# Two units of the last layer side by side in 64-row tiles, and all stores of x on ScalarE's queue

## The edit

In 30 of the 48 pairs of units, pairs 2 to 11 (of the groups 0 to 3) and 24 to 43 (of the groups 8 to 14), each matmul of 128 rows becomes matmuls on the lower or the upper 64 rows of TensorE, written in turns. The lower half makes its part of one unit while the upper makes its part of the other, then they change over; two pairs go together, and the banks are taken by pairs out of six (`ps_o` and `ps_h`) and not singly out of four. The product of the low part of `w2` with the 64 channels is made once for a unit, in one half of the rows alone (`y_upper` is a copy of the high part for the upper rows). That makes 5 + 4 steps of two half matmuls for two units in place of ten matmuls. The low part of the 64 channels goes from VectorE to GpSimd, except in groups 0 and 8, and the instructions that make the high parts go from two to four in a group. All stores of x leave SyncE's queue for ScalarE's, whose program waits for the sums before each; the last group is stored in five pieces and not six. GpSimd's sums for the corner take the two tiles of a pair one after the other, without `diff`. Some splits of x and of y have other places.

```diff
+ROW_PAIRS = ((2, 12), (24, 44))
+PAIR_BANKED = ((0, 12), (24, 48))
+PAIRS_OF_FIRST = 12
 HALF = KC // 2
+LAST_STORES = ((0, 2), (2, 3), (3, 4), (4, 5), (5, 6))
...
+STORES_IN_A = {LATE_TILE // 2: 3, LATE_TILE // 2 + 2: 4, LATE_TILE // 2 + 4: 5}
...
+        def o_bank(u):
+
+            if within(u // 2, PAIR_BANKED):
+                turn = u // 2 + 2 * (u // 2 < PAIRS_OF_FIRST)
+                return (ps_o + ps_h)[2 * (turn % 3) + u % 2]
+            return ps_o[u % O_BANKS]
...
-            store_group(0)
-            for b in range(1, ALL_GROUPS - X_SLOTS):
-                store(b, 0, HALF)
-                reload(X_SLOTS + b - 1)
-                store(b, HALF, KC)
-            reload(ALL_GROUPS - 1)
-            for c in range(len(CHUNKS) - 1):
+            for g in range(X_SLOTS, ALL_GROUPS):
+                reload(g, 0)
+                reload(g, 1)
+            for c in range(len(CHUNKS)):
                 read_cols(1, c)
-            read_cols(1, len(CHUNKS) - 1)
-            store(6, 0, HALF)
-            store(6, HALF, KC)
-            for b in range(7, ALL_GROUPS - 1):
-                store_group(b)
-            for k in range(KC):
-                store(ALL_GROUPS - 1, k, k + 1)
...
+            def wait_for_banks(u):
...
+                else:
+                    pe.wait_ge(s_add, 2 * (p - 3) + 2)
+
+            def row_products(u, upper):
+
+                b, k = divmod(u, KC)
+                own, c = slice(DR * upper, DR * (upper + 1)), slice(k * P, (k + 1) * P)
+                rest = y_rest[own, b % 2, :, :, :, :].rearrange("p t w v n -> p (t w v n)")
+                hi, lo = (part[own, b % 2, :, :, :].rearrange("p t w n -> p (t w n)") for part in (y_hi, y_lo))
+                steps = [(w2_hi[own, 1, c], rest), (w2_hi[own, 0, c], hi), (w2_lo[own, 0, c], hi), (w2_hi[own, 0, c], lo)]
+                if u % 2 == 0 and not upper:
+                    steps.insert(1, (w2_lo[own, 1, c], rest))
+                if u % 2 == 1 and upper:
+                    steps.insert(1, (w2_lo[own, 1, c], y_upper[own, b % 2, :, :, :, :].rearrange("p t w v n -> p (t w v n)")))
+                return steps
+
+            def row_half(p, second):
+
+                b, k = divmod(2 * p, KC)
+                units = (2 * p + 1, 2 * p) if second else (2 * p, 2 * p + 1)
+                if second:
+                    for half in s_row:
+                        pe.wait_ge(half, row_pairs_up_to(p))
+                if not second:
+                    wait_for_banks(2 * p)
+                    if k == 0:
+                        pe.wait_ge(s_yrest_hi, 2 * (b + 1))
+                        wait_for_rest(b)
+                count = HALF + 1 if second else HALF + 2
+                for step in range(count):
+                    if not second and k == 0 and step == 2:
+                        pe.wait_ge(s_yhi, y_parts_before(b + 1))
+                    if not second and k == 0 and step == count - 1:
+                        pe.wait_ge(s_ylo, y_parts_before(b + 1))
+                    for upper in range(2):
+                        w, y = row_products(units[upper], upper)[step]
+                        ins = nc.tensor.matmul(o_bank(units[upper])[:], w, y, start=step == 0 and not second, stop=step == count - 1 and second,
+                                               tile_position=(DR * upper, 0))
+                        if step == count - 1:
+                            ins.then_inc(s_o if second else s_row[upper], 1)
+
+            def row_quartet(p):
+                row_half(p, False)
+                row_half(p + 1, False)
+                row_half(p, True)
+                row_half(p + 1, True)
...
+                        p = (KC * n + k) // 2
+                        if within(p, ROW_PAIRS):
+                            if p % 2 == 0 and k % 2 == 0:
+                                row_quartet(p)
+                            continue
...
+            def store(b, first, end):
+                act.wait_ge(s_add, KC * b + end)
+                s = b % X_SLOTS
+                act.dma_start(out[b, :, :, first:end, :].rearrange("p t k n -> p t (k n)"),
+                              x[:, s, :, first:end, :].rearrange("p t k n -> p t (k n)")).then_inc(s_out[s], 16)
...
-                for v in range(2):
-                    own = slice(v * DR, (v + 1) * DR)
-                    ins = nc.scalar.activation(y_rest[own, b % 2, :, :, v, :], y_of(cols_rest, g)[own], ACT.Abs)
-                ins.then_inc(s_yrest_hi, 1)
+                lower, upper = slice(0, DR), slice(DR, P)
+                nc.scalar.activation(y_rest[lower, b % 2, :, :, v, :], y_of(cols_rest, g)[(lower, upper)[v]], ACT.Abs)
+                nc.scalar.activation(y_upper[upper, b % 2, :, :, 1 - v, :], y_of(cols_rest, g)[(upper, lower)[v]], ACT.Abs).then_inc(s_yrest_hi, 1)
...
+                    if n == GROUPS - 1 and not second:
+                        store(n - 1, 0, HALF)
+                        store(n - 1, HALF, KC)
+                    elif n == GROUPS - 1:
+                        store(n, 0, HALF)
+                    elif n != GROUPS - 2:
+                        if n > 0 and n - 1 not in STORES_IN_A.values() and n != LATE_STEP:
+                            store(n - 1, HALF, KC)
+                        if n < ALL_GROUPS - 1:
+                            store(n, 0, HALF)
+            for first, end in LAST_STORES:
+                store(ALL_GROUPS - 1, first, end)
...
-                        if k == min(n, 1) and n in SPLIT_IN_B:
-                            split_y(SPLIT_IN_B[n])
-                        if k >= HALF and n == LATE_STEP:
-                            split_x(LATE_TILES[k - HALF])
+                        if k == min(n, 1) and n in SPLIT_IN_B and n not in SPLIT_FIRST and n != LATE_STEP:
+                            split_main(SPLIT_IN_B[n])
+                        for t in LATE_AFTER.get((n, k), ()):
+                            split_x(t)
...
+            def split_rest(b, pairs):
+                pool.wait_ge(s_acc, pairs)
+                for v in range(2):
+                    own = slice(v * DR, (v + 1) * DR)
+                    pool.wait_ge(s_yrest_hi, 2 * b + 1 + v)
+                    if b > 1 or v:
+                        pool.wait_ge(s_yrest, 2 * (b - b // GROUPS - 1) + v)
+                    nc.gpsimd.tensor_tensor(y_rest[DR:P, b % 2, :, :, v, :], y_of(cols_rest, b % GROUPS)[own],
+                                            (y_rest, y_upper)[v][own, b % 2, :, :, v, :].bitcast(F32), ALU.subtract).then_inc(s_yrest, 1)
```

More of the change, by code:

```diff
@@ L68 @@
 LATE_TILES = [LATE_TILE, LATE_TILE + 1, LATE_TILE + 2]
+LATE_AFTER = {(LATE_STEP, 1): LATE_TILES[:2], (LATE_STEP, KC - 1): LATE_TILES[2:], (LATE_STEP + 1, KC - 1): [LATE_TILE + 6]}
 HALVED = 4
@@ L81, in x_splits @@
     return t + 1 + min(t + 1, HALVED)
+DELAYED = {LATE_TILE // 2: [LATE_TILE + 3], LATE_TILE // 2 + 1: [LATE_TILE + 4, LATE_TILE + 5], LATE_TILE // 2 + 2: [LATE_TILE + 7, LATE_TILE + 8]}
+IN_B4 = LATE_TILE + 6
 def tiles_in(a):
+    if a in DELAYED:
+        return DELAYED[a]
     return [t for t in (2 * a + 3, 2 * a + 4) if HALVED <= t < 2 * ALL_PAIRS and t not in LATE_TILES]
@@ L91 @@
 UNITS_AFTER_Y = (0, UNITS_BEFORE_Y)
-BLOCKS_FIRST = (0, 2, 3)
+BLOCKS_FIRST = (0, 1, 2)
 REST_AFTER = (6, 7)
-REST_IN_A, MAIN_IN_A = {24: 7}, {25: 7}
+STORES_IN_A = {LATE_TILE // 2: 3, LATE_TILE // 2 + 2: 4, LATE_TILE // 2 + 4: 5}
+REST_IN_A, MAIN_IN_A = {24: 7, 25: 7}, {26: 7}
 SPLIT_IN_B = {b: b + 1 for b in range(ALL_GROUPS - 1) if b not in (6, GROUPS - 1)}
+SPLIT_FIRST = (2, 8, 10, 12, 14)
 LO_IN_B = {0: PAIRS + 3, 4: 21, 5: 23}
@@ L200, in lowpass_kernel @@
         s_yrest = sem("y_rest_ready")
+        s_yrest_y = sem("y_rest_of_first_group_ready")
         s_o = sem("out_unit_done")
+        s_row = [sem(f"{half}_row_products_done") for half in ("lower", "upper")]
         s_add = sem("out_unit_added")
@@ L219, in y_bank_of, with within, row_pairs_up_to @@
             return (cols_rest if rest else cols)[:, 4 * m:4 * (m + 1), :], int(rest)
+        def within(p, ranges):
+            return any(first <= p < end for first, end in ranges)
+        def row_pairs_up_to(p):
+            return sum(min(p + 1, end) - first for first, end in ROW_PAIRS if p >= first)
+        def o_bank(u):
[3 more added lines that the diff above has]
+            return ps_o[u % O_BANKS]
         def y_parts(b):
@@ L234, in load, with reload @@
                              xt[g, :, tiles, :, :].rearrange("p t k n -> p (t k n)")).then_inc(s_x[a % (2 * X_SLOTS)], 16)
[L236 to L242, removed]
-                store(b, 0, HALF)
-                store(b, HALF, KC)
-            def reload(g):
+            def reload(g, pair):
                 sp.wait_ge(s_out[g % X_SLOTS], 2 * 16)
-                load(2 * g)
-                load(2 * g + 1)
+                load(2 * g + pair)
             def read_cols(i, c):
@@ L256, in read_cols @@
                     sp.wait_ge(s_ylo, y_parts_before(GROUPS * i))
```

(142 more changed lines are left out.)

8 lines of the change are left out of this document (4 added, 4 removed).

## What the kernel has to compute

```python
def fft_low(x):                      # 64 x 64 pixels, 192 channels
    fft = fftshift(fft2(x, norm='forward')) * mask     # 32 x 32 low frequencies kept
    return abs(ifft2(ifftshift(fft), norm='forward').real)

xs = einsum('bhwc,dc->bhwd', x, W1) + b1               # 768 -> 192
xs = gelu(xs, approximate=False)
xs = fft_low(xs)
xs = einsum('bhwd,cd->bhwc', xs, W2) + b2              # 192 -> 768
return x + xs                                          # x: 16 x 64 x 64 x 768, float32
```

## Baseline

| | |
|---|---|
| time, median of 3 (lowest to highest) | 284.22 us (283.86 to 289.81) |
| profiled execution | 282.99 us, span of its slowest core 281.2 us |
| spans of the eight cores | 277.7 to 281.2 us, granted clock 0.997 to 1.000 |
| TensorE busy | 269.4 us (96%) |
| VectorE busy | 232.1 us (83%) |
| ScalarE busy | 133.7 us (48%) |
| GpSimd busy | 56.4 us (20%) |
| chain that ended last | TensorE 68%, VectorE 14%, DMA 9%, issue 3% |

### Its profile

The page is one execution under the profiler, slowest core; times in us unless marked ns, Lnnn a source line. Parts: engine busy times, 40 slices in busy tenths (PEclk is TensorE's granted clock), DMA queues, the critical chain, the costliest instruction groups (busy, mean ns, idle before and its releaser), DMA issues.

```text
span 281.2 us, 4396 instructions; the slowest of 8 cores (277.7 to 281.2 us)
## 1 busy us (share of the span) xinstructions
PE 269.4 (96%) x1559; PEld 242.7 (86%) x1559; DVE 232.1 (83%) x410; ACT 133.7 (48%) x251; POOL 56.4 (20%) x74
## 2 busy tenths in 40 slices
PE   7699999999999899999999999999999999999994
PEld 5598999999999897887989899999889888888882
DVE  3489999999997587988997979996668888888873
ACT  4457766787664583225544537774017522222200
POOL 0005332867435100000221102443100000000000
PEclk9999999999999999999999999999999999999998
DMA  7999999999895400778999978697695276666667
GB/s 172 247 306 288 329 290 256 286 321 220 229 253 144 102 0 22 272 249 293 348 289 309 331 226 328 211 232 181 138 244 202 77 259 225 224 222 228 224 222 228
DMA packets 51557, 64.85 MB, mean 231 GB/s; under 512 B 10832, under 2 KB 47056, under 8 KB 51536
## 3 DMA queue, kind: packets, MB, share of 16 engines
q1 hardware_dynamic: 42832, 58.29, 70.2%
q10 hardware_dynamic: 8704, 6.29, 7.4%
HBM read 33.12 MB, written 31.46 MB: 230 GB/s over the span
## 4 chain that ended last, share of the span: by engine, by line
PE 68%; DVE 14%; DMA 9%; issue 3%; ACT 2%; POOL 1%; SPq 1%; ACTq 0%; DVEq 0%
PE ps_h L325 12%; PE ps_o L404 8%; PE ps_o L412 8%; PE ps_o L405 8%; PE ps_o L413 8%; PE ps_o L386 8%; PE ps_o L420 8%; DVE xlo L585 6%; PE ps_h L326 5%; DMA x<-w1t_dram 3%; DVE hid_lo L606 3%; DMA x<-xt_dram 3%; DMA rows<-filt 2%; DVE hid L596 2%; DVE hid L600 2%
## 5 line engine op out<-in xcount | busy, mean ns | idle before, releaser
L325 PE MATMUL ps_h<-w1s,xhi 128*128 128x384 f32 x360 | 104.4, 358 | 0.2 <-DVE xlo L585 0.2
L326 PE MATMUL ps_h<-w1s,xlo 128*128 128x192 f32 x360 | 90.1, 250 | 0.0
L651 DVE SCALAR_TENSOR_TENSOR x<-ps_o,b_cols,x 128x512 f32<-128x512 f32 x96 | 69.2, 747 | 17.8 <-PE ps_o L420 17.7
L326 PEld LDWEIGHTS ps_h<-w1s,xlo 128*128 128x128 f32 x360 | 68.7, 191 | 0.1
L325 PEld LDWEIGHTS ps_h<-w1s,xhi 128*128 128x128 f32 x360 | 67.5, 188 | 0.9 <-DVE xlo L585 0.8
L585 DVE TENSOR_TENSOR xlo<-x,xhi 128x768 fp32r<-128x768 f32 x60 | 60.4, 1007 | 0.8 <-ACT xhi L466 0.8
L466 ACT ACTIVATE xhi<-x 128x768 fp32r<-128x768 f32 x60 | 49.7, 834 | 18.4 <-PE ps_h L326 9.2
L715 POOL TENSOR_TENSOR diff<-hid 128x192 f32<-128x192 f32 x30 | 21.4, 715 | 117.3 <-ACT hid L474 117.2
L404 PE MATMUL ps_o<-y_rest,w_hi 128*128 128x512 f32 x96 | 38.4, 400 | 0.3 <-DVE x L651 0.3
L412 PE MATMUL ps_o<-y_hi,w_hi 128*128 128x512 f32 x96 | 38.1, 397 | 0.0
L413 PE MATMUL ps_o<-y_hi,w_lo 128*128 128x512 f32 x96 | 38.1, 396 | 0.0
(11 more groups left out here) (52 smaller groups left out, 296.1 us busy)
## 6 DMA issues: line engine op xcount, KB each, us to landing
out_dram<-x SPq DMA_DIRECT2D x30, 768.0 KB, 5.2
x<-xt_dram SPq DMA_DIRECT2D x29, 768.0 KB, 8.0
rows<-filt ACTq DMA_DIRECT2D x32, 192.0 KB, 6.9
cols<-rows SPq DMA_DIRECT2D x16, 256.0 KB, 8.0
cols_rest<-rows SPq DMA_DIRECT2D x16, 128.0 KB, 7.2
x<-xt_dram SPq DMA_DIRECT2D x8, 192.0 KB, 7.4
out_dram<-x SPq DMA_DIRECT2D x6, 256.0 KB, 3.0
x<-xt_dram SPq DMA_DIRECT2D x2, 384.0 KB, 6.9
```

The costliest lines, as they stand in the source:

```text
L325: nc.tensor.matmul(h[:, 0:2 * D], hi, w1s[:, k, :], start=k == 0, stop=False)
L326: return nc.tensor.matmul(h[:, D:2 * D], lo, w1s[:, k, 0:D], start=False, stop=k == KC - 1)
L651: nc.vector.scalar_tensor_tensor(x_unit, ps_o[u % O_BANKS][:].rearrange("p (t n) -> p t n", t=GTILES), b2_cols[:, k:k + 1], x_unit, ALU.ad ...
```

## Timing with the edit

The edit saved 0.9% of the run time.

The changed kernel took 282.06 us (median of 20 runs, 280.23 to 285.70) against 284.66 us of the kernel before beside it (20 runs). The ratio is 0.991, with a 95% interval from 0.9885 to 0.9934: faster by 0.9%, which is 0.009 x 284.22 = 2.6 us, where 4.5 us were forecast. A second series on one chip gave 281.45 us against 284.50 us, ratio 0.989 (0.9824 to 0.9959).

What follows compares the result with a forecast made beforehand. TensorE was taken to bound the kernel nearly everywhere; 5 to 6 us saved by row tiles, less perhaps 1 us for mode changes and bank waits, gave net about 4.5 us from 284.2: 279.7 us, range 275.5 to 285.5.

Steps and rivals of the forecast that it cites:

- TensorE bounds the kernel nearly everywhere: Last layer: TensorE busy 15.00 of 15 us, so places in its stream count, a 512-column matmul starting every 0.235 us.
- The second matmul of a step adds some 5 ns: Nine two-matmul steps per pair of units: 2.16 us instead of 2.35, so 30 pairs save 5.7 us, taken as 5 to 6.
- term of 1 us for changes of mode and banks: Where row tiles begin and end: changes of mode and waits for banks cost perhaps 1 us of the saving.
- A part of the 2 us of the first image may come back as waits for x: Ten pairs in the first image: DMA soon runs at 0.93 of its time, so some of their saving may be lost.
- VectorE can follow: Six adds take 4.48 us and y_rest moves to GpSimd, so VectorE keeps up as six units shrink from 7.05 to about 6.5 us.
- The way to slower: Row halves' weight loads or matmuls do not overlap: 18 places per pair, not ten, 56 us more; slower given 0.10.

## Looking back

### Why the prediction was right in direction and range, and too high in the gain

The forecast was 279.7 us, 4.5 us less than before, within 275.5 to 285.5. The kernel took 0.991 of the time before, about 281.7 us on the same scale: 2.6 us less. The direction and the range held, in part by luck. The row tiles gave 4.0 + 2.1 = 6.1 us, with the changes of form already off, where the sum had 4.5; the waits for x took back about 4 us, where the sum had nothing. The first miss hid a part of the second.

**The main cause of the outcome.** The row tiles took 2.1 us out of the groups of the first image (28.5 us with all of the change but the row tiles, 26.4 with them) and 4.0 us out of the last stage (58.82 to 54.86), and on the cores that come late to group 0 up to 4 us came back between them, most of it as waits for x. Another 0.5 us was saved in group 0, where the kernel before waits once for a bank. The same change with the stores of x put back on SyncE's queue took 278.68 us where the change itself took 281.45 us on the same chip, ratios 0.980 and 0.989 to the kernel before. An earlier series had 0.990 for it and 0.991 for the change, so the size of this difference is uncertain; its direction is seen in the traces. In the profile of that earlier series the slowest core was late before the stores matter, with a granted clock of 0.63 from 93 to 96 us. In the changed kernel a store of group 1 landed 13.25 us after its issue and the reload of its slot 8.78 us after its own, where before they took 10.8 and 5.2 us. With the stores on SyncE's queue the same reload landed after 4.9 us, as the later stores stand behind it in one queue, and TensorE waited for nothing from the end of group 3 to the end of group 4. With the stores on ScalarE's queue but row tiles in the last stage alone there was no such wait either, so it takes both, the faster groups ahead and the second queue. With half of the bytes left out of the stores of groups 0 to 3, and the queues as in the change, the waits went too and the ratio was 0.980.

The Trainium skill, "DMA: Bandwidth & Descriptors", section "Issuing engines are not separate DMA queues", says that DMAs begun by different engines run on the same 16 DMA engines and interleave. The trace agrees: with a second queue the rate from 130 to 142 us was 293 GB/s against 310 before, no higher, while the reload took 8.78 us and not 5.2.

**TensorE bounds the kernel nearly everywhere, and the spacing of its starts counts, not the 0.40 us of one matmul.** Right. Half matmuls still last 0.39 us, two run side by side, and a step of two starts every 0.23 us.

**The second matmul of a step adds some 5 ns, so 30 pairs save 5 to 6 us and not 7.1.** It adds nothing that the trace shows: steps of two start every 0.234 us in the last stage, as single matmuls did before. The loss that was measured is of another kind: changes between 128-row and 64-row matmuls, 0.19 us on the way in and as much on the way out, and one wait for a bank that costs 0.38 us. Nine steps for ten places in 20 pairs should save 4.7 us; 4.0 were saved. The term of 1 us for changes of mode and banks was about right: 0.7 us in the last stage and 0.3 in the first image, where ten pairs saved 2.07 us of 2.35. The Trainium skill, "TensorEngine Tiling (Array Packing)", section "Key Properties", says that a change of tiling mode drains TensorE. The trace agrees in so far as the first two steps took 0.32 and 0.34 us in place of 0.23 each, both ways; a second spacing of 0.31 to 0.34 us also follows waits without a change of mode.

**A part of the 2 us of the first image may come back as waits for x.** The mechanism was named, but the sum had nothing for it, and this is the step that failed. All of the 2.1 us and more came back on most cores that come late to group 0; on the slowest the stretch from the end of group 3 to the start of group 6 grew from 62.3 to 66.4 us. With row tiles in the last stage alone the ratio was 0.988, so those of the first image were worth nothing measurable under this order of transfers. The prediction gave no thought to the second half of the change, that stores on a queue of their own no longer stand behind the reloads. Nor did it ask what a late x holds up: VectorE's program has the split of x ahead of the sums of group 4, so that this group waits as well.

**VectorE can follow.** Right in the last stage but for the one bank at its start: from 230 to 245 us VectorE's busy time fell from 12.24 to 10.85 us of 15 and TensorE was busy for 15.00.

**The way to slower: the two halves do not overlap, about 340 us.** It did not happen.

The 0.5 us by which groups 0 to 3 were shorter even without row tiles (28.5 against 29.0) are one wait in group 0: before, two starts lie 0.72 us apart at 109.4 us, until a sum of VectorE has freed a bank, and with the rest of the change that pause is gone. Not shown is whether it goes by the new order of the banks or by VectorE's lighter program; no run tells them apart.

### What to carry to other kernels

Where 64-row halves are left over from a product of 128 + 64, two units side by side in row tiles cost one place in the stream for two half matmuls; keep such steps together, since each change of form cost some 0.2 us here. A gain of pace ahead of a stretch whose transfers fill the DMA engines is worth what the next load allows: look at the landing of that load, not at the busy share. And a queue of its own for stores is no gift where a load is what the program waits for: here one queue with the load ahead of the store worked as a priority, 4.9 us to landing in place of 8.78.

### What was not expected of the hardware

- The weight loads of both halves, 0.19 us each in the trace, hide behind a step of 0.23 us: 18 loads and 18 half matmuls fit in nine steps.
- A late load can cost more than the wait. In the profile of the first series core 0 waited 3.44 us within group 4 for VectorE's sums, and then the granted clock of TensorE fell to 1.2 GHz, its lower level (the last three columns are clock, DMA share, GB/s):

```profile
144.00:147.00 3.00, 1.06 (x5) 0.53 (x3) 1.66 (x4) 2.00 (x4) 0.00 (x0) 1.00 1.00 324
147.00:150.00 3.00, 1.50 (x4) 1.21 (x5) 2.11 (x3) 2.93 (x7) 1.87 (x3) 0.61 0.99 337
150.00:153.00 3.00, 3.00 (x9) 2.32 (x8) 2.82 (x5) 1.67 (x4) 1.32 (x2) 0.50 0.86 338
```

  Before the fall TensorE was busy for 1.06 of 3 us; at the lower clock it made nine matmuls in 3 us. Core 6 of the same execution, which waited 2.72 us at this place, fell to 0.50 as well; core 5, which waited 2.17 us, and the core that waited 1.61 us in the other profile kept 1.00 there. That the wait made the clock fall is read from this order alone; no run was made for it.
- In the profile of the second series the cores differ by over 5 us in when they come to group 0 (100.1 to 105.6 us), and only the four that come after 102 us have waits of more than half a microsecond before group 5. The latest of them had a granted clock of 0.51 from 93 to 96 us, ahead of group 0. The slowest core, which sets the time, is one of these four, so the mean of the cores shows less of the loss than the time does.
